# A recommendation tower: late comparisons by halves of the samples, table 0 in thirds, layer 3 as a column

## What was changed

The comparisons of tables 9 and 10 first cover only samples 0 to 255; those for samples 256 to 511 are made when both tables are through, and TensorE waits for them chunk by chunk. In table 0 VectorE makes the low part's second half before the last two comparisons, and TensorE goes through the chunks in three groups (0 to 3, 4 and 5, 6 and 7). The zero padding of `spread_f` and the filling of `pairs` with ones move to the start of VectorE's work, from GpSimd and from behind the last comparisons. Layer 3 has `h2` as its stationary and the column of weights as its moving operand, so that a tile's result is a 128 x 1 column, and the output is stored as 128 x 4.

```diff
@@ -103,7 +103,7 @@
         w2s = sb("w2s", [128, CHUNKS1, HIDDEN2])
         smalls = sb("smalls", [128, 2 * CHUNKS2])
         b2s, w3s = smalls[:, 0:CHUNKS2], smalls[:, CHUNKS2:2 * CHUNKS2]
-        y = wd[0:1, 1, :]
+        y = wd[:, 1, 0:TILES]
         h1 = sb("h1", [128, 2, CHUNKS1, TILE])
         h2 = sb("h2", [128, 2, CHUNKS2, TILE])
 
@@ -170,8 +170,9 @@
         def parts(i):
             return [(0, half(i)), (half(i), CHUNKS[i])] if i == 0 else [(0, CHUNKS[i])]
 
-        def onehots_to(i, chunk):
-            return sum(CHUNKS[0:i]) + chunk + 1
+        def onehots_to(i, chunk, second=False):
+
+            return sum(CHUNKS[0:i]) + chunk + 1 + second * sum(CHUNKS[n] for n in late)
 
         def highs_to(i, chunk):
 
@@ -256,9 +257,6 @@
 
         @block.gpsimd
         def _(pool):
-
-            for start, end in ((ID_ROWS, 64), (64, 128)):
-                nc.gpsimd.memset(spread_f[start:end, :], 0.0).then_inc(spread_padded, 1)
             pool.wait_ge(gather_ids_loaded, 16)
             for t in range(TILES):
                 for n in range(N_GATHERED):
@@ -390,8 +388,15 @@
                 if i >= STAGES:
                     dve.wait_ge(table_selected, i - STAGES + 1)
                 dve.wait_ge(ids_relative, i + 1)
+                samples = slice(0, HALF_BATCH if i in late else BATCH)
                 for c in range(first, last):
-                    nc.vector.tensor_scalar(onehot[i % STAGES][:, c, :], ids_h[:, i % ID_BUFFERS, :], float(c),
+                    nc.vector.tensor_scalar(onehot[i % STAGES][:, c, samples], ids_h[:, i % ID_BUFFERS, samples], float(c),
+                                            None, ALU.is_equal).then_inc(onehot_ready, 1)
+
+            def second_onehots(i):
+                samples = slice(HALF_BATCH, BATCH)
+                for c in range(CHUNKS[i]):
+                    nc.vector.tensor_scalar(onehot[i % STAGES][:, c, samples], ids_h[:, i % ID_BUFFERS, samples], float(c),
                                             None, ALU.is_equal).then_inc(onehot_ready, 1)
 
             def split_low(i, n):
@@ -415,10 +420,11 @@
                         split_low(t + 1, 1)
                         make_onehot(t + 1, half(t + 1) + 1, CHUNKS[t + 1])
                     if t + 1 == N_ONEHOT:
+                        for n in late:
+                            second_onehots(n)
                         dve.wait_ge(mlp_loaded, MLP_LOADED)
                         nc.vector.tensor_tensor(wd[:, 0, :], wd[:, 0, :], wd[:, 1, :], ALU.add
                                                 ).then_inc(weights_added, 1)
-                        nc.vector.memset(pairs[0:32, :, :, :], 1.0).then_inc(pairs_filled, 1)
                 elif kind == "batch" and batch_placer(batch_no(t, i)) == 1:
                     place_batch(dve, copy, 1, t, i)
                 elif kind == "copies":
@@ -429,16 +435,20 @@
                                             ALU.add, ALU.max).then_inc(h2_ready[1], 1)
                 elif kind == "result":
                     dve.wait_ge(layer3_done, t + 1)
-                    nc.vector.tensor_copy(y[:, t * TILE:(t + 1) * TILE], last_layers[0:1, TILE:2 * TILE]
+                    nc.vector.tensor_copy(y[:, t:t + 1], last_layers[:, TILE:TILE + 1]
                                           ).then_inc(y_ready, 1)
 
             nc.vector.memset(zeros[:, :], 0.0).then_inc(zeros_ready, 1)
 
             for first, last in ((ID_ROWS, 64), (64, 128)):
                 nc.vector.memset(ids_f[first:last, :], 0.0).then_inc(ids_padded, 1)
-            for n in range(2):
-                make_onehot(0, half(0) * n, half(0) * (n + 1))
-                split_low(0, n)
+                nc.vector.memset(spread_f[first:last, :], 0.0).then_inc(spread_padded, 1)
+            nc.vector.memset(pairs[0:32, :, :, :], 1.0).then_inc(pairs_filled, 1)
+            make_onehot(0, 0, half(0))
+            split_low(0, 0)
+            make_onehot(0, half(0), half(0) + 2)
+            split_low(0, 1)
+            make_onehot(0, half(0) + 2, CHUNKS[0])
             for s in STEPS:
                 step(*s)
 
@@ -470,7 +480,8 @@
                     if t >= STAGES:
                         pe.wait_ge(table_placed, t - STAGES + 1)
                     samples = slice(0, HALF_BATCH if t in late else BATCH)
-                    for first, after in ((0, half(t)), (half(t), CHUNKS[t])):
+                    thirds = ((0, half(t)), (half(t), half(t) + 2), (half(t) + 2, CHUNKS[t]))
+                    for first, after in thirds if t == 0 else ((0, half(t)), (half(t), CHUNKS[t])):
 
                         order = [(part, c) for c in range(first, after) for part in (high, low)]
                         if t == 0:
@@ -494,6 +505,7 @@
                         placer = batch_placer(BEFORE_LATE)
                         pe.wait_ge(batch_placed[placer], placed_by(placer, BEFORE_LATE + 1))
                     for c in (2 * i - 2, 2 * i - 1):
+                        pe.wait_ge(onehot_ready, onehots_to(t, c, second=True))
                         for part in (high, low):
                             last = nc.tensor.matmul(late[t], part[t % STAGES][:, c, :],
                                                     onehot[t % STAGES][:, c, HALF_BATCH:BATCH],
@@ -588,8 +600,8 @@
                 elif kind == "layer3":
                     for c in range(CHUNKS2):
                         pe.wait_ge(h2_ready[c], t + 1)
-                        last = nc.tensor.matmul(last_layers[0:1, TILE:2 * TILE], w3s[:, c:c + 1],
-                                                h2[:, t % 2, c, :], start=(c == 0), stop=(c == CHUNKS2 - 1))
+                        last = nc.tensor.matmul(last_layers[:, TILE:TILE + 1], h2[:, t % 2, c, :],
+                                                w3s[:, c:c + 1], start=(c == 0), stop=(c == CHUNKS2 - 1))
                     last.then_inc(layer3_done, 1)
 
             pe.wait_ge(zeros_ready, 1)
@@ -660,8 +672,8 @@
     nc = bacc.Bacc("TRN2", target_bir_lowering=False, num_devices=1)
     aps = {n: nc.dram_tensor(n, a.shape, mybir.dt.from_np(a.dtype), kind="ExternalInput").ap()
            for n, a in arrays.items()}
-    out = nc.dram_tensor("out", (1, BATCH), mybir.dt.float32, kind="ExternalOutput").ap()
+    out = nc.dram_tensor("out", (TILE, TILES), mybir.dt.float32, kind="ExternalOutput").ap()
     dlrm_tower(nc, aps["gather_ids"], aps["onehot_ids"], aps["spread"], [aps[f"tbl_{f}"] for f in range(FEATURES)], aps["dense_t"], aps["w_pairs"], aps["w_dense"],
                aps["small"], aps["w2"], aps["identity"], out)
     r = run_bass_kernel_spmd(nc, [arrays], core_ids=[0])
-    return r.results[0]["out"].reshape(BATCH, 1)
+    return r.results[0]["out"].T.reshape(BATCH, 1)
```

## The program it belongs to

```python
# B = 512 samples, F = 26 tables of 1000 to 125000 rows x 128 floats, D = 128
e = jnp.stack([tbl_0[ids[:, 0]], ..., tbl_25[ids[:, 25]]], axis=1)      # B x 26 x 128
sd = jnp.einsum('bfd,bd->bf', e, dense)                                  # dots with the dense row
ss = jnp.einsum('bfd,bgd->bfg', e, e)                                    # dots of all pairs
pairs = ss[:, iu, ju]                                                    # upper triangle, 325
h = jnp.concatenate([dense, sd, pairs, dense], axis=1)                   # B x 607
h = jnp.maximum(h @ W_top1 + b_top1, 0.0)                                # 607 x 512
h = jnp.maximum(h @ W_top2 + b_top2, 0.0)                                # 512 x 256
y = h @ W_top3                                                           # 256 x 1
```

## Where the time went without the edit

| | before |
|---|---|
| time, median of 3 runs | 107.5 us (106.58 to 107.91) |
| profiled execution, its time | 106.93 us |
| profiled execution, its span | 105.1 us |
| granted TensorE clock | 1.00 |
| PE busy, share of the span | 100.6 us, 96% |
| DVE busy | 72.5 us, 69% |
| ACT busy | 64.0 us, 61% |
| POOL busy | 63.0 us, 60% |

### Profiler output for the unedited kernel

How to read it: one execution, slowest core, us unless ns; L and a number is a source line. 1 busy time by engine, 2 the same in 40 slices (tenths; PEclk the granted TensorE clock), 3 DMA queues, 4 the chain that set the end, 5 groups by cost and what they waited for, 6 DMA issues and landing times.

```text
span 105.1 us, 2729 instructions
## 1 busy us (share of the span) xinstructions
PE 100.6 (96%) x1078; PEld 89.5 (85%) x1078; DVE 72.5 (69%) x192; ACT 64.0 (61%) x131; POOL 63.0 (60%) x66
## 2 busy tenths in 40 slices
PE   6999999999999999998899989999999999998992
PEld 6877788888888888886799989999989999897890
DVE  2099999999999999999707813994089840496102
ACT  5465658858995999999207952855071941484120
POOL 7877777777877777777777777777777000000000
PEclk9999999999999999999999999999999999999999
DMA  2888998675889999521222222221222000000000
GB/s 65 237 272 200 209 278 196 209 220 105 260 318 281 292 304 259 187 53 39 59 66 53 53 58 51 56 50 50 59 64 56 27 6 0 6 0 0 0 0 1
DMA packets 5030, 12.35 MB, mean 117 GB/s; under 512 B 1725, under 2 KB 1853, under 8 KB 5018
## 3 DMA queue, kind: packets, MB, share of 16 engines
q1 hardware_dynamic: 3050, 8.18, 26.9%
q0 software_dynamic: 1920, 3.94, 15.2%
q10 hardware_dynamic: 48, 0.07, 0.2%
HBM read 12.18 MB, written 0.00 MB: 116 GB/s over the span
## 4 chain that ended last, share of the span: by engine, by line
PE 69%; DVE 24%; issue 4%; ACT 1%; DVEq 0%
PE dots L485 16%; PE dots L540 15%; PE hidden L567 10%; DVE onehot L394 10%; DVE pairs L387 9%; PE hidden L485 7%; PE last_layers L464 5%; DVE low L402 4%; PE turned L520 3%; PE hidden L584 3%; PE last_layers L584 3%; PE dots L458 2%; PE turned L567 2%; PE hidden L556 2%; PE last_layers L591 1%
## 5 line engine op out<-in xcount | busy, mean ns | idle before, releaser
L274 POOL DMA_INDIRECT rows<-tbl,gather_idx x60 | 60.3, 1005 | 18.1 <-issue 17.5
L394 DVE TENSOR_SCALAR onehot<-ids_h 125x512 fp32r<-125x512 f16 x88 | 32.5, 429 | 3.7 <-ACT ids_h L320 3.7
L387 DVE COPY pairs<-dots 31x128 f32<-31x128 f32 (+5 forms) x64 | 18.4, 287 | 18.1 <-PE dots L540 16.2
L314 ACT COPY pairs<-dots 31x128 f32<-31x128 f32 (+5 forms) x64 | 16.1, 251 | 15.6 <-PE dots L540 14.3
L485 PE MATMUL dots<-onehot,high 125*128 125x512 f32 (+1 forms) x64 | 23.7, 393 | 0.0
L485 PE MATMUL dots<-onehot,low 125*128 125x512 f32 (+1 forms) x64 | 22.3, 368 | 0.5 <-DVE low L402 0.5
L330 ACT CAST high<-table 125x1024 fp32r<-125x1024 f32 (+1 forms) x12 | 11.8, 981 | 8.2 <-DMA table<-tbl 8.1
L540 PEld LDWEIGHTS dots<-embT 128*64 128x64 f32 x512 | 15.3, 138 | 1.3 <-issue 1.1
L540 PE MATMUL dots<-embT 128*64 128x54 f32 x512 | 15.8, 222 | 0.7 <-DVE pairs L387 0.4
L402 DVE TENSOR_TENSOR low<-table,high 125x512 fp32r<-125x512 f32 x22 | 15.1, 684 | 0.3
L485 PEld LDWEIGHTS dots<-onehot,low 125*128 125x128 f32 x64 | 11.9, 188 | 3.1 <-DVE low L402 1.4
(11 more groups left out here) (54 smaller groups left out, 109.5 us busy)
## 6 DMA issues: line engine op xcount, KB each, us to landing
table<-tbl SPq DMA_DIRECT2D x10, 448.0 KB
wp<-w_pairs SPq DMA_DIRECT2D x2, 512.0 KB, 5.8
rows<-tbl,gather_idx POOLq DMA_INDIRECT x60, 2.7
table<-tbl SPq DMA_DIRECT2D x10, 52.0 KB
wd<-w_dense SPq DMA_DIRECT2D x1, 512.0 KB, 5.2
w2s<-w SPq DMA_DIRECT2D x1, 512.0 KB, 5.8
table<-tbl SPq DMA_DIRECT2D x2, 224.0 KB
denseT<-dense_t SPq DMA_DIRECT2D x1, 256.0 KB, 4.4
```

The lines of the kernel that those rows point to most:

```text
L274: pool.indirect_dma_start(out=rows[:, t % 2, n, :], out_offset=None, in_=tables[GATHERED_TABLES[n]][:, :], in_offset=bass.IndirectOffsetOn ...
L314: return nc.scalar.copy(dst, src)
L387: return nc.vector.tensor_copy(dst, src)
L394: nc.vector.tensor_scalar(onehot[i % STAGES][:, c, :], ids_h[:, i % ID_BUFFERS, :], float(c), None, ALU.is_equal).then_inc(onehot_ready, 1)
```

## On the chip

Change in run time: -1.0%.

The changed kernel took 106.5 us, median of 20 runs (105.49 to 108.96); the kernel before took 107.16 us in 20 runs beside them (106.55 to 109.36). The ratio is 0.9897, with a 95% interval of 0.9862 to 0.9931: about 1.1 us sooner. The profiled execution took 106.3 us, its span is 104.5 us, and the granted clock 0.999.

The account below looks back on a forecast made before the run. The prediction took VectorE's comparisons to bound the kernel up to the first dots, with ScalarE's copies capping the gain. Its terms, 0.95 + 0.15 + 0.1, about 1.2 us, gave 106.3 us, range 105.1 to 107.3.

Parts of the forecast that it names:

- VectorE's last subtraction: Before the first dots: thirteen shortened comparisons at about 0.20 us each bring it about 1.9 us sooner.
- The second halves: Sixteen second halves on VectorE cost some 3.3 us, almost all beside the 3.96 us of dots.
- The cap by ScalarE: Before the first dots: ScalarE, busy without a gap, limits the gain there to 0.95 us.
- How ScalarE ends the wait: Before the first dots: ScalarE's copy of table 10 can move only from 50.92 to 49.97.
- The loads: ScalarE taken as busy without a gap up to the last batch's copy at 49.06; no term for varying loads.
- The start: Paddings and filling barely fit before VectorE's first comparison at 5.36; sooner gathers and finer table 0 may give 0.1 to 0.2.
- the late spread of ids: At the start: paddings on VectorE delay the first spread, one part of the slower case of 108.0 us.
- Layer 3 as a column: Layer 3 gains 0.1 to 0.2 us in all; 128 small pieces in the store may cost as much.
- The sum: Whole kernel: 0.95 + 0.15 + 0.1, about 1.2 us, 1.1% sooner.

## Looking back

### Why the prediction was right

**What happened.** 106.3 us was forecast, 106.5 measured. The changed kernel is 1.0% faster, about 1.1 us (0.66 by the medians of all executions), mainly since VectorE's comparisons for the last two looked-up tables no longer all stand before the first dots. Thirteen half comparisons of 0.224 us instead of full ones of 0.346 brought VectorE's last subtraction from 48.6 to 47.2 us. That is 1.4 sooner, where 1.9 was forecast with 0.20 for a half comparison. TensorE was through with table 10 at 49.5 us instead of 50.9, where over 2 us was forecast. The second halves cost 3.6 us (3.3 forecast) and were hidden as forecast, though only the last 0.7 us of them under the dots: most ran beside TensorE's last matmuls and its wait. That edit alone measured 0.9937 (0.9905 to 0.9969), 0.7 us; it was forecast to give 0.95.

**The cap by ScalarE: right.** The forecast did not count the whole earlier finish of VectorE and TensorE (about 2 us), because ScalarE's copies are back to back up to the last one. In the profile after, TensorE is idle for 1.17 us and ScalarE ends the wait; in two traces of the changed kernel and in those of three variants that leave ScalarE's copies alone (the halves by themselves, the paddings back on GpSimd, the large weights held back), the dots start 8.14 to 8.27 us after ScalarE's cast of table 10, wherever that cast falls (42.20 to 43.93 us). In the kernel before it was 9.17. With the copy of the last batch moved to VectorE the lag fell to 7.30. In the kernel before VectorE set the dots: 0.91 us of work put ahead of its last subtraction moved them by 1.08. The same test in the changed kernel, where it should have cost nothing, was inconclusive, since a late load had left VectorE 1.9 us behind in the one trace.

**How ScalarE ends the wait: partly wrong, at no cost.** The forecast had the dots wait for the copy of table 10, at 49.97 plus 0.6. They wait for the copy of the last batch, 0.04 us, and then 0.74 us of four matmuls that reuse its bank. The two come to the same: 50.43 and 51.40 measured in two executions, 50.7 forecast.

**The loads: missed.** ScalarE's line of work was taken from one trace as if it were fixed. Its casts wait for table loads, and these land up to 1 us apart from one execution to the next (cast of table 9 at 38.14 and 39.15 us in two executions of the same kernel). Before, VectorE's line hid that, at least in one trace, in which the cast of table 10 came 1.26 us later and VectorE's comparisons were not moved; now it shows, so one pair of traces had 0.27 us of gain at the dots and another 1.24. Holding back 1.5 MB of weights took those waits for tables 9 and 10 away, and measured 0.9859 (0.9841 to 0.9876) to the kernel before, with its four times within 0.45 us, against 0.990 (0.9859 to 0.994) and 1.3 us for nine of the change.

**The start: wrong sign.** 0.1 to 0.2 us of gain was forecast; by itself the other start costs 0.4 us (ratio 1.004, 1.0009 to 1.007). The forecast had the paddings and the filling fit before VectorE's first comparison at 5.36 us. They did not: the filling ended at 5.75, and in the run of this edit alone, and in one of the two traces of the change, the comparison came right behind it, at 5.75. That comparison was not the only mark either. The paddings' reader is the first spread of ids, which went from 4.28 to 4.68 us, and in the other trace of the change the comparison waited for it until 5.99. VectorE takes 1.20 us for each padding of 1375 halves, but 0.27 for 256 words of `ids_f`, which hold 512 halves. The Trainium skill gives a reason for the difference (VectorE: DVE Perf Modes, section Zero memsets can be issued as uint32): a fill takes a cycle per element whatever its type, and a zero fill of a whole number of 4-byte words can be issued as words, an odd number of halves not. The rows agree in kind: the 256 words are marked uint32, the 1375 halves f16. They do not agree with one fixed time per element, which is 1.05 ns over the 256 and 0.87 over the 1375. Nothing here tried a matrix padded to an even width. The forecast named the late spread of ids as a danger, but gave it no term in the sum.

**Layer 3 as a column: right.** 0.1 to 0.2 us in the layer against as much in the store was forecast, 0.1 in the sum; alone it measured 0.9982 (0.9959 to 1.0004). Both sides were larger: the last tile from its dots to its last copy went from 16.90 to 16.39 us (in the chain, 0.53 to 0.34 for the first layer 3 in that stretch, 1.98 to 1.89 for the matmuls behind it, and two copies of 0.28 now 0.16), and the stretch from the last copy to the end of the span from 1.53 to 1.85, with 128 pieces of 16 bytes in place of one row. The Trainium skill says that transfers under 512 B do not reach the line rate (DMA: Bandwidth & Descriptors, Specifications); the store's 0.3 us more is in that sense, but no run here varied the piece alone.

**The sum.** Forecast 0.95 + 0.15 + 0.1 = 1.2 us. The parts alone gave 0.7, -0.4 and 0.2, 0.5 together, against 1.1 for the whole, each to about 0.2 to 0.4. So the sum came out nearer than its terms: those of the halves and of the start were both too high, by 0.25 and 0.55, and that did not show in the whole. Either the 0.6 us between the parts and the whole is noise, which these intervals allow, or the start costs less once ScalarE and the loads pace the tables. To that extent the near hit is luck. With the paddings put back on GpSimd the whole measured 0.9869 (0.9819 to 0.9919), too wide to tell.

### What to carry to other kernels

When the chain of waits goes through one engine and a second is busy without a gap up to the same point, a cut of the first is worth only the gap that the second leaves; count the second's line before adding up what is saved. Then ask what the second waits for: here it was loads that vary between executions, so one trace was not enough to place it, and holding back 1.5 MB that nobody needed yet measured best of all that was tried on top of the change, 0.4 us below it with intervals that overlap. Weights moved out of the way of one transfer can land in the way of another: moved to 38 us (with 0.5 MB more) they delayed the last gathers and undid the whole gain, in two kernels; held to 47 us they did not.

Work moved to an idle engine must be measured twice: against its first reader, and against that engine's next own operation. Here it came 0.4 us late for both.

### What the runs showed of the hardware

- A comparison of 256 samples has a pace of 0.224 us and one of 512 of 0.346: halving the elements saves 35%, and about 0.10 us is fixed (an estimate from these two paces). Splitting sixteen comparisons in two costs 1.6 us of VectorE.
- A gather of 128 rows, 2.5 us to landing when little else moves, took 6.48 us beside 2.0 MB of weights.
- In the profiled execution of the changed kernel with extra work on VectorE (112.92 us), TensorE stood 3.01 us waiting for gathers, and the clock fell afterwards. The timeline, then busy times and, after the five engines, the granted clock by stretch:

```profile
88.94 0.55 PE L533 MATMUL dots<-ident,rows 128*128 128x128 f32 x3 [3.01 <-DMA rows<-tbl,gather_idx]
89.33 3.10 PE L580 MATMUL hidden<-pairs,wp 128*128 128x128 f32 x16
...
82.00:88.00 6.00, 3.94 (x34) 3.55 (x33) 3.11 (x8) 3.90 (x12) 4.13 (x5) 1.00 0.18 46
88.00:92.00 4.00, 3.06 (x18) 3.06 (x19) 0.81 (x1) 0.00 (x0) 0.00 (x0) 0.74 0.08 20
```

The mean granted clock was 0.74 from 88 to 92 us, which mixes the full 2.4 GHz and the lower 1.2 GHz; it was 0.87 from 92 to 97 us and 1.00 again from 97 to 103.4. Sixteen matmuls took 3.10 us (2.93 in the chain) that take 1.79 in the chain elsewhere. Shorter waits for gathers, 1.74 and 2.27 us in the two kernels that loaded the weights last, left the granted clock at 1.00 in every stretch up to 104 us.
